# Where the last layer's weights are made ternary: sums on ScalarE and the nine passes on GpSimd instead of VectorE

## The chip, the cores and the metric

One Trainium2 chip, eight cores, one program on all of them. The tokens of two sequences (2 x 1024, width 256) are dealt to the cores: four cores per sequence, 256 tokens for each. Nothing is exchanged between the cores. The metric is the device time, in microseconds (us), of the slowest of the eight.

## The reference

```python
# x: (2, 1024, 256), cond: (2, 256)
h   = gru_like_scan(cond, x)                 # gated recurrence over 1024 steps
moe = top-2 of 14 experts on h:              # w1 (14,256,512), gelu, w2 (14,512,256)
x   = x + clip(h + moe, -100, 100)
E   = modulated 256x256 mix of x with cond   # weight, normalised by rsqrt of a row sum
# last layer: a feed-forward with three weights, INNER = 1024
def weight_quant(w):
    scale = 1 / clip(mean(abs(w)), 1e-5)
    return clip(round(w * scale), -1, 1) / scale
def act_quant(x): ...                        # 8-bit steps of each token's largest value
gate = silu(act_quant(E) @ weight_quant(w_gate).T)
up   = act_quant(E) @ weight_quant(w_up).T
x    = x + act_quant(gate * up) @ weight_quant(w_down).T
```

The three weights have 1024 x 256 values each; every core makes all three ternary for itself.

## The kernel before, in words

The kernel writes out each engine's instructions by hand, and semaphores order them. Three stages follow one another. First the recurrence (to about 132 us). Then the fourteen experts (about 132 to 229 us). Then the tail: the mix, the two rounds of quantised products and the store.

**The expert loop.** TensorE runs, for e = 0 to 13, `down(e)` (24 matmuls, line 482) and then `up(e + 2)` (24 matmuls, line 469), strictly in that order. ScalarE runs `hidden(e)`: Gelu of the two halves of `up(e)` (line 720), each followed by a half-precision copy (line 723). After that it runs `high`: two copies of the fp32 weights to fp16 (line 710). VectorE runs, for each e, `hidden_low(e + 1)` (line 1066, the rest of the hidden values), `low(e + 1, 1)` and `low(e + 3, 0)` (line 1070, the rest of two weight halves) and `accumulate(e)` (line 1140, two instructions that read PSUM). Each of the first three reads two operands of 128 x 1024 from SBUF; the two of `accumulate` read one operand from PSUM and one from SBUF.

The waits that matter: `down(e)` waits for `low(e, 1)` and for `hidden_low(e)`. `hidden(e)` waits for `hidden_low(e - 1)`, because the fp32 hidden values have one buffer. `up(e, 0)` waits for `low(e, 0)`.

**The last layer's weights** arrive as `l1_raw`, three pieces of 128 x 2048 fp32, by three DMAs that SyncE issues when the recurrence ends. In the kernel before, VectorE does all the work on them: `magnitudes(i)` (line 1107) after experts 5, 6 and 7; TensorE adds the sums over the partitions after `down(8)` (`weight_sums`, line 459); `weight_scales` makes three scales after expert 8; and nine passes `ternary(n)` (lines 1125, 1127, 1129), two of them after each of experts 8 to 11 and one after expert 12. For each of the three pieces the passes are: multiply by the scale and add a rounding constant; subtract the constant and take the smaller of it and 1; take the larger of it and -1 and write bf16 into `l1_q`. TensorE waits for all three pieces (`wq_made` at 3) after the mix matmuls (line 524) and before the transposes of the quantised activations (line 534).

GpSimd makes constants at the start, and between the recurrence and expert 2 it prepares the mix: lines 281, 282, 284 and 287. Then it has nothing to do.

Of the kernel before, what the change touches and what calls it, by code (L numbers as in the profile page):

```python
# [46 lines left out]
ROUND = 1.5 * 2.0 ** 23  # L47

F32, F16, BF16, I32 = mybir.dt.float32, mybir.dt.float16, mybir.dt.bfloat16, mybir.dt.int32
ALU, ACT = mybir.AluOpType, mybir.ActivationFunctionType  # L50
X, XY = mybir.AxisListType.X, mybir.AxisListType.XY
# [6 lines left out]
def build(nc, a):  # L58
    ctx = ExitStack()
    with ctx:  # L60
# [95 lines left out]
        l1_raw = pre[:].rearrange("p i g b c -> p (i g b c)").bitcast(F32).rearrange("p (i c) -> p i c", i=3)  # L156
        l1_q = cut(parts, 0, 3 * INNER * KD // 2).bitcast(BF16).rearrange("p (i c) -> p i c", i=3)
# [4 lines left out]
        wabs, wsum, wscale = (cut(room, 8330 + 4 * i, 3) for i in range(3))  # L162
# [96 lines left out]
        def _(pool):  # L259
# [26 lines left out]
            pool.wait_ge(s["pool_chain"], 5)  # L286
            g.tensor_tensor(dnorm[:], msum[:], mhalf[:], ALU.pow).then_inc(s["dnorm_made"], 1)

        @block.tensor
        def _(pe):  # L290
            mm = nc.tensor.matmul
# [164 lines left out]
            def weight_sums():  # L456
                pe.wait_ge(s["wabs_made"], 3)
                pe.wait_ge(s["gateT_copied"], 1)
                mm(p_wsum, ones[:], wabs[:], start=True, stop=True, skip_group_check=True).then_inc(s["wsum_made"], 1)

            def up(e, half):
                if half == 0 and e > 1:
                    pe.wait_ge(s["lo_made"], done_at[e, 0])
                if e > 1:
                    pe.wait_ge(s["hid32_made"], 2 * (e - 2) + half + 1)
                for f in (2 * half, 2 * half + 1):
                    for i, (part, states) in enumerate(((0, hT_hi), (1, hT_hi), (0, hT_lo))):
                        for k in range(KD):
                            last = mm(p_up[e % 2][half][:, f % 2 * TOK:(f % 2 + 1) * TOK], w1_part(e, part)[:, k, f * P:(f + 1) * P],  # L469
                                      states[:, k], start=(i + k == 0), stop=(i == 2 and k == KD - 1), skip_group_check=True)  # L470
                last.then_inc(s["up_made"], 1)

            def down(e):
                if e > 1:
                    pe.wait_ge(s["lo_made"], done_at[e, 1])
                pe.wait_ge(s["hid_made"], e + 1)
                if e > 1:
                    pe.wait_ge(s["acc_made"], NT * (e - 1))
                for t in range(NT):
                    for i, (values, part) in enumerate(((hid_hi, 0), (hid_hi, 1), (hid_lo, 0))):  # L480
                        for f in range(KF):
                            last = mm(p_dn(e, t), values[:, e % 2, f, t * P:(t + 1) * P], w2_part(e, part)[:, f],  # L482
                                      start=(i + f == 0), stop=(i == 2 and f == KF - 1), skip_group_check=True)
                    last.then_inc(s["dn_made"], 1)

            def turn_gates():
                pe.wait_ge(s["gate_made"], 1)
                for t in range(NT):
                    last = nc.tensor.transpose(p_small[0:NE, P + t * P:P + (t + 1) * P], gate[:, t], ident[:])
                last.then_inc(s["gateT_made"], 1)  # L490

            def base():
                pe.wait_ge(s["gateT_copied"], 1)
                for t in range(NT):
                    mm(p_base[:, t * D:(t + 1) * D], gateT[:, t * P:(t + 1) * P], b2_sb[:], start=True, stop=True, skip_group_check=True)
                    for k in range(KD):
                        last = mm(p_base[:, t * D + k * P:t * D + (k + 1) * P], hT_all[:, k, t * P:(t + 1) * P], ident_h[:],
                                  start=False, stop=True, skip_group_check=True)
                last.then_inc(s["base_made"], 1)
# [6 lines left out]
            up(1, 1)  # L506
            for e in range(NE):
                down(e)
                if e == 8:
                    weight_sums()  # L510
                if e == 1:
                    turn_gates()
                if e + 2 < NE:
                    up(e + 2, 0)
                if e == 1:
                    base()
                if e + 2 < NE:
                    up(e + 2, 1)
# [43 lines left out]
        def _(act):  # L562
            A = nc.scalar.activation
# [140 lines left out]
            def high(e, which):  # L704
                act.wait_ge(ld_e[e], 16)
                if which:
                    act.wait_ge(s["dn_made"], NT * (e - 1))
                else:
                    act.wait_ge(s["up_made"], 2 * (e - 1))
                A(w_part(e, which, 0), w_raw(e, which), ACT.Copy, scale=W_SCALE).then_inc(s["hi_made"], 1)  # L710

            def hidden(e):
                for half in range(2):
                    act.wait_ge(s["up_made"], 2 * e + half + 1)
                    if e:
                        act.wait_ge(s["hid_made"], e)
                    if e > 1:
                        act.wait_ge(s["dn_made"], NT * (e - 1))
                    for f in (2 * half, 2 * half + 1):
                        A(hid[:, f], p_up[e % 2][half][:, f % 2 * TOK:(f % 2 + 1) * TOK], ACT.Gelu, bias=b1_sb[:, e, f:f + 1],  # L720
                          scale=1.0 / PRE_SCALE).then_inc(s["gelu_made"], 1)
                    act.wait_ge(s["gelu_made"], KF * e + 2 * half + 2)
                    A(hid_hi[:, e % 2, 2 * half:2 * half + 2], hid[:, 2 * half:2 * half + 2], ACT.Copy).then_inc(s["hid32_made"], 1)  # L723
# [13 lines left out]
            for e in range(2, NE):  # L737
                hidden(e)
                if e == 2:
                    act.wait_ge(s["gateT_made"], 1)  # L740
                    A(gateT, p_small[0:NE, P:P + TOK], ACT.Copy).then_inc(s["gateT_copied"], 1)
                high(e, 1)
                if e + 2 < NE:
                    high(e + 2, 0)

            act.wait_ge(s["x_chain"], NT + 4)
            act.wait_ge(s["pool_chain"], 5)
# [19 lines left out]
        def _(dve):  # L767
            V = nc.vector
# [206 lines left out]
            with dve.Fori(0, bodies):  # L975
# [17 lines left out]
                for n in range(DELTA, END):  # L993
# [14 lines left out]
                    if n == DELTA + 2:  # L1008
                        V.tensor_reduce(moved_3[:], d_h[:, DELTA // NBL % 2, NBL - 1], XY, ALU.max,
                                        apply_absolute_value=True).then_inc(s["worst_s"], 1)  # L1010
# [91 lines left out]

            chained(V.tensor_scalar(gate_dn[:], gate[:], 1.0 / W_SCALE, None, ALU.mult))

            def magnitudes(i):

                V.tensor_reduce(wabs[:, i:i + 1], l1_raw[:, i], X, ALU.add, apply_absolute_value=True).then_inc(s["wabs_made"], 1)

            def weight_scales():

                dve.wait_ge(s["wsum_made"], 1)
                V.tensor_scalar(wsum[:], p_wsum, 1.0 / (INNER * D), 1e-5, ALU.mult, ALU.max).then_inc(s["wsc_made"], 1)
                dve.wait_ge(s["wsc_made"], 1)
                V.reciprocal(wscale[:], wsum[:]).then_inc(s["wsc_made"], 1)

            def ternary(n):

                i, stage_ = n // 3, n % 3
                w = l1_raw[:, i]
                if n == 0:  # L1120
                    dve.wait_ge(s["wsc_made"], 2)
                if stage_:
                    dve.wait_ge(s["wq_chain"], 2 * i + stage_)
                if stage_ == 0:
                    V.tensor_scalar(w, w, wscale[:, i:i + 1], ROUND, ALU.mult, ALU.add).then_inc(s["wq_chain"], 1)
                elif stage_ == 1:
                    V.tensor_scalar(w, w, ROUND, 1.0, ALU.subtract, ALU.min).then_inc(s["wq_chain"], 1)
                else:
                    V.tensor_scalar(l1_q[:, i], w, -1.0, None, ALU.max).then_inc(s["wq_made"], 1)


            hidden_low(1)
            low(3, 0)
# [14 lines left out]
            for e in range(1, NE):  # L1148
                if e + 1 < NE:
                    hidden_low(e + 1)  # L1150
                    low(e + 1, 1)
                if e + 3 < NE:
                    low(e + 3, 0)
                if e == 1:
                    dve.wait_ge(s["base_made"], 1)
                    V.tensor_copy(acc.rearrange("p n d -> p (n d)"), p_base[:, 0:NT * D]).then_inc(s["base_taken"], 1)
                    dve.wait_ge(s["base_taken"], 1)
                    accumulate(0)
                accumulate(e)
                if e in (5, 6, 7):  # L1160
                    if e == 5:
                        dve.wait_ge(s["ld_l1"], 16 * 3)
                    magnitudes(e - 5)
                if e == 8:
                    weight_scales()
                if 8 <= e <= 12:
                    for n in range(2 * (e - 8), min(2 * (e - 7), 9)):
                        ternary(n)

            for t in range(NT):  # L1170
                dve.wait_ge(s["mix_made"], t + 1)
# [117 lines left out]
```

## Time and profile before

| | |
|---|---|
| median of 3 runs | 252.79 us (252.78 to 254.8) |
| the profiled execution's own time | 255.76 us |
| span of its slowest core (core 2) | 253.5 us |
| spans of the eight cores | 248.8 to 253.5 us |
| busy on core 2, share of the span | TensorE 79%, VectorE 77%, ScalarE 65%, GpSimd 3% |

The busy shares are averages over three stages with different limits, so they say little about a change in one stage. The profiled execution spent 2.3 us outside the span of its slowest core, and it was 3.0 us longer than the median of the runs.

### The profile page before, as it was taken

The numbers are of one execution on the slowest core, as the hardware profiler recorded it, in microseconds if no ns is written. First come the engines' busy times: TensorE is split into PE (matmuls) and PEld (weight loads), VectorE is DVE, ScalarE is ACT, GpSimd is POOL, SyncE is SP. The second block draws the span as 40 slices with busy tenths as digits, with TensorE's granted clock in tenths as the row PEclk, the third lists the DMA queues.
The fourth block names the chain that finished last, engine by engine and source line by source line (L and its number), as shares of the span: only waits on it lengthen the run. The fifth ranks groups of instructions, "written<-read, shape, count | busy, mean of one in ns | idle before, by whom it ended". The sixth has DMA issues, their size and how long they took to land.

```text
span 253.5 us, 4567 instructions; the slowest of 8 cores (248.8 to 253.5 us)
## 1 busy us (share of the span) xinstructions
PE 199.8 (79%) x1397; PEld 149.2 (59%) x1398; DVE 196.0 (77%) x356; ACT 164.3 (65%) x307; POOL 6.8 (3%) x21
## 2 busy tenths in 40 slices
PE   0385799994999967755349799999999999964834
PEld 0283466663888834423137676888888888742322
DVE  0067789999798999999946737666999999996392
ACT  3236878882988887764658875677777777610640
POOL 5000000000000000000003020000000000000000
PEclk9999999999999999999957988888888888888675
DMA  5999920000492000000008995445100000000001
GB/s 159 260 322 353 332 98 0 3 1 0 133 261 109 0 1 0 3 0 0 1 4 229 282 310 175 143 129 171 61 0 0 3 0 4 1 0 0 0 0 41
DMA packets 4946, 22.75 MB, mean 90 GB/s; under 512 B 1198, under 2 KB 1596, under 8 KB 2748
## 3 DMA queue, kind: packets, MB, share of 16 engines
q1 hardware_dynamic: 4492, 22.47, 28.4%
q8 instruction: 11, 0.18, 0.3%
q14 instruction: 11, 0.09, 0.1%
q10 hardware_dynamic: 432, 0.01, 0.1%
HBM read 22.21 MB, written 0.26 MB: 89 GB/s over the span
## 4 chain that ended last, share of the span: by engine, by line
PE 55%; DVE 17%; issue 12%; ACT 10%; DMA 4%; DVEq 1%; ACTq 1%; PEldq 0%
PE bank L300 17%; PE bank L482 16%; PE bank L469 14%; DMA real<-in_real 4%; PE bank L295 3%; ACT room L627 2%; DVE room L920 2%; ACT room L720 1%; PE bank L383 1%; DVE room L995 1%; DVE room L926 1%; DVE room L1066 1%; DVE state L840 1%; DVE room L1204 1%; PE bank L414 1%
## 5 line engine op out<-in xcount | busy, mean ns | idle before, releaser
L482 PE MATMUL bank<-w_split_sb,room 128*128 128x256 f16 x336 | 46.0, 303 | 4.2 <-DVE w_split_sb L1070 2.3
L482 PEld LDWEIGHTS bank<-w_split_sb,room 128*128 128x128 f16 x336 | 35.9, 108 | 12.4 <-issue 5.3
L300 PE MATMUL bank<-parts 128*128 128x256 f16 x192 | 29.0, 307 | 14.4 <-ACT parts L577 7.0
L469 PE MATMUL bank<-hT_hi,w_split_sb 128*128 128x256 f16 x224 | 39.4, 307 | 0.0
L627 ACT ACTIVATE room<-bank,vb_act 128x256 f32<-128x256 f32 x72 | 30.2, 475 | 13.3 <-PE bank L300 13.0
L720 ACT ACTIVATE room<-bank,b_sb 128x256 f32<-128x256 f32 x56 | 23.4, 467 | 17.6 <-PE bank L469 14.8
L300 PEld LDWEIGHTS bank<-parts 128*128 128x128 f16 x192 | 20.5, 109 | 19.6 <-issue 15.6
L300 PE MATMUL bank<-room,parts 128*128 128x256 f16 x144 | 21.5, 272 | 8.0 <-DVE room L1000 8.0
L469 PEld LDWEIGHTS bank<-hT_hi,w_split_sb 128*128 128x128 f16 x224 | 24.5, 110 | 5.0
L295 PE MATMUL bank<-pre,ident_in 128*128 128x512 f16 x72 | 23.8, 385 | 4.4 <-DVE room L926 4.4
L1066 DVE TENSOR_TENSOR room<-room 128x1024 f16<-128x1024 f32 x14 | 17.1, 1221 | 11.0 <-ACT room L723 11.0
L469 PE MATMUL bank<-hT_lo,w_split_sb 128*128 128x256 f16 x112 | 24.5, 305 | 0.0
L300 PEld LDWEIGHTS bank<-room,parts 128*128 128x128 f16 x144 | 13.4, 97 | 17.8 <-issue 11.7
L300 PE MATMUL bank<-state,parts 128*128 128x256 f16 x160 | 23.5, 278 | 0.0
L1070 DVE SCALAR_TENSOR_TENSOR w_split_sb<-main,w_split_sb 128x1024 f16<-128x1024 f32 x16 | 19.2, 1219 | 1.5 <-ACT w_split_sb L710 1.5
L840 DVE TENSOR_TENSOR_SCAN state<-keep,taken 128x515 f16<-128x515 f16 x16 | 19.6, 1228 | 0.1
L723 ACT ACTIVATE room<-room 128x512 f16<-128x512 f32 x28 | 17.6, 630 | 2.6
L300 PEld LDWEIGHTS bank<-state,parts 128*128 128x128 f16 x160 | 16.0, 100 | 5.1 <-issue 0.6
L710 ACT ACTIVATE w_split_sb<-main 128x1024 f16<-128x1024 f32 x16 | 16.3, 1040 | 0.0
L920 DVE TENSOR_TENSOR_SCAN room<-room 128x515 f32<-128x515 f32 x12 | 14.7, 1227 | 0.7
L469 PEld LDWEIGHTS bank<-hT_lo,w_split_sb 128*128 128x128 f16 x112 | 12.3, 110 | 2.6
L1140 DVE SCALAR_TENSOR_TENSOR room<-bank,room 128x256 f32<-128x256 f32 x28 | 12.2, 477 | 0.7 <-PE bank L482 0.5
(181 smaller groups left out, 285.5 us busy)
## 6 DMA issues: line engine op xcount, KB each, us to landing
main<-in_w SPq DMA_DIRECT2D x10, 1024.0 KB, 10.9
head<-in_w SPq DMA_DIRECT2D x4, 1024.0 KB, 8.3
head<-in_pairs SPq DMA_DIRECT2D x5, 512.0 KB, 9.3
pre<-in_wgT SPq DMA_DIRECT2D x1, 1024.0 KB, 13.1
pre<-in_wuT SPq DMA_DIRECT2D x1, 1024.0 KB, 15.7
pre<-in_wdT SPq DMA_DIRECT2D x1, 1024.0 KB, 19.2
head<-in_uw SPq DMA_DIRECT2D x1, 768.0 KB, 13.4
x_res<-in_x_res SPq DMA_DIRECT2D x1, 256.0 KB
```

Of the source, the lines that this page charges most:

```text
L295: mm(sums(gt, n)[:], weights[:], pre[:, part, gt, n % NBL], start=(part == pieces[0]), stop=True, skip_group_check=True)
L300: last = mm(sum_m(gt, n, m), weights[:, gt, k, m * P:(m + 1) * P], values[:, k], start=(first and k + m == 0), stop=True, skip_group_check ...
L469: last = mm(p_up[e % 2][half][:, f % 2 * TOK:(f % 2 + 1) * TOK], w1_part(e, part)[:, k, f * P:(f + 1) * P], states[:, k], start=(i + k == ...
L482: last = mm(p_dn(e, t), values[:, e % 2, f, t * P:(t + 1) * P], w2_part(e, part)[:, f], start=(i + f == 0), stop=(i == 2 and f == KF - 1), ...
L627: last = A(values[:, n % of, m], sum_m(gt, n, m), ACT.Tanh, bias=vb_act[:, gt * KD + m:gt * KD + m + 1], scale=0.5 / SUM_SCALE)
L710: A(w_part(e, which, 0), w_raw(e, which), ACT.Copy, scale=W_SCALE).then_inc(s["hi_made"], 1)
L720: A(hid[:, f], p_up[e % 2][half][:, f % 2 * TOK:(f % 2 + 1) * TOK], ACT.Gelu, bias=b1_sb[:, e, f:f + 1], scale=1.0 / PRE_SCALE).then_inc(s ...
L723: A(hid_hi[:, e % 2, 2 * half:2 * half + 2], hid[:, 2 * half:2 * half + 2], ACT.Copy).then_inc(s["hid32_made"], 1)
L840: V.tensor_tensor_scan(flat(state16[:, n % NBL])[:, 0:SPAN], flat(keep16[:, n % 3])[:, 0:SPAN], flat(taken16[:, n % 2])[:, 0:SPAN], 0.0, A ...
L920: V.tensor_tensor_scan(flat(state32[:, n % NBL])[:, 0:SPAN], flat(keep[:, n % 3])[:, 0:SPAN], flat(taken[:, n % 2])[:, 0:SPAN], 0.0, ALU.m ...
L1066: V.tensor_tensor(hid_lo[:, e % 2], hid, hid_hi[:, e % 2], ALU.subtract).then_inc(s["hid_made"], 1)
L1070: V.scalar_tensor_tensor(out=w_part(e, which, 1), in0=w_raw(e, which), scalar=W_SCALE, in1=w_part(e, which, 0), op0=ALU.mult, op1=ALU.subt ...
```

## The change

ScalarE sums the magnitudes: at the end of its work for experts 3, 4 and 5 it makes one pass `Abs` with an accumulated sum over one piece, and throws the values into `l1_q`, which is rewritten later. TensorE adds the sums over the partitions after `down(6)` and not after `down(8)`. VectorE makes the three scales after expert 6 and no longer touches the weights. GpSimd waits for the scales and then makes the nine passes one after the other; the second and third pass of a piece wait for the pass before them.

```diff
+            pool.wait_ge(s["ld_l1"], 16 * 3)
+            pool.wait_ge(s["wsc_made"], 2)
+            for i in range(3):
+                w = l1_raw[:, i]
+                g.tensor_scalar(w, w, wscale[:, i:i + 1], ROUND, ALU.mult, ALU.add).then_inc(s["wq_chain"], 1)
+                pool.wait_ge(s["wq_chain"], 2 * i + 1)
+                g.tensor_scalar(w, w, ROUND, 1.0, ALU.subtract, ALU.min).then_inc(s["wq_chain"], 1)
+                pool.wait_ge(s["wq_chain"], 2 * i + 2)
+                g.tensor_scalar(l1_q[:, i], w, -1.0, None, ALU.max).then_inc(s["wq_made"], 1)
...
             for e in range(NE):
                 down(e)
-                if e == 8:
+                if e == 6:
                     weight_sums()
...
                 high(e, 1)
                 if e + 2 < NE:
                     high(e + 2, 0)
+                if e in (3, 4, 5):
+                    if e == 3:
+                        act.wait_ge(s["ld_l1"], 16 * 3)
+
+                    A(l1_q[:, e - 3], l1_raw[:, e - 3], ACT.Abs, accum_out=wabs[:, e - 3:e - 2]).then_inc(s["wabs_made"], 1)
...
                 accumulate(e)
-                if e in (5, 6, 7):
-                    if e == 5:
-                        dve.wait_ge(s["ld_l1"], 16 * 3)
-                    magnitudes(e - 5)
-                if e == 8:
+                if e == 6:
                     weight_scales()
-                if 8 <= e <= 12:
-                    for n in range(2 * (e - 8), min(2 * (e - 7), 9)):
-                        ternary(n)
```

The four parts stand in the program of GpSimd, of TensorE, of ScalarE and of VectorE, in this order. The functions `magnitudes` and `ternary` go. Nothing else is changed.

## Rows read from the trace of the kernel before

**Rows 1.** Busy time by engine, cores 2 and 7; columns PE, PEld, DVE, ACT, POOL, clock, DMA.

```profile
160.00:225.00 65.00, 63.13 (x481) 51.88 (x479) 57.83 (x64) 46.41 (x78) 0.00 (x0) 0.81 0.16 50
...
160.00:225.00 65.00, 55.50 (x495) 48.02 (x493) 60.61 (x67) 45.91 (x79) 0.00 (x0) 0.99 0.15 50
```

**Rows 2.** The same columns on core 2, ten microseconds in the loop's middle.

```profile
190.00:200.00 10.00, 10.00 (x80) 8.33 (x78) 10.00 (x10) 7.09 (x12) 0.00 (x0) 0.81 0.01 2
```

**Rows 3.** Waits on core 2, 155 to 232 us: total, times, longest (us).

```profile
PE bank L482 <- DVE w_split_sb L1070: 2.3, 1, 2.3
```

**Rows 4.** Waits on core 7, 165 to 226 us.

```profile
PE bank L482 <- DVE w_split_sb L1070: 8.3, 6, 2.8
...
PE bank L459 <- DVE room L1107: 1.2, 1, 1.2
```

**Rows 5.** Timeline of TensorE, core 2: down(8), (10), (12), (13), transposes.

```profile
194.29 3.33 PE L482 MATMUL bank<-w_split_sb,room 128*128 128x256 f16 x24
...
207.06 3.32 PE L482 MATMUL bank<-w_split_sb,room 128*128 128x256 f16 x24
...
219.82 3.31 PE L482 MATMUL bank<-w_split_sb,room 128*128 128x256 f16 x24
225.40 3.31 PE L482 MATMUL bank<-w_split_sb,room 128*128 128x256 f16 x24 [2.27 <-DVE w_split_sb L1070]
...
234.56 0.55 PE L534 MATMUL bank<-ident_bf,main 128*128 128x128 bf16 x4 [2.81 <-DVE main L1188]
```

**Rows 6.** VectorE's instructions on the last layer's weights, durations in ns (min/median/max).

```profile
L1107 DVE TENSOR_REDUCE room<-pre x3: 2276/2276/2276, 181.7 to 194.5; 128x1 f32<-128x2048 f32 x3
L1125 DVE TENSOR_SCALAR pre<-pre,room x3: 1276/1280/1286, 201.4 to 220.2; 128x2048 f32<-128x2048 f32 x3
```

**Rows 7.** Timeline of VectorE, core 2: accumulate(6), hidden_low(8) and two low, last low.

```profile
187.29 0.87 DVE L1140 SCALAR_TENSOR_TENSOR room<-bank,room 128x256 f32<-128x256 f32 x2
...
190.27 1.22 DVE L1066 TENSOR_TENSOR room<-room 128x1024 f16<-128x1024 f32 x1
191.41 2.35 DVE L1070 SCALAR_TENSOR_TENSOR w_split_sb<-main,w_split_sb 128x1024 f16<-128x1024 f32 x2
...
223.82 1.22 DVE L1070 SCALAR_TENSOR_TENSOR w_split_sb<-head,w_split_sb 128x1024 f16<-128x1024 f32 x1
```

**Rows 8.** Timeline of ScalarE, core 2: a table load, experts 6 and 13.

```profile
135.14 1.28 ACT L720 ACT_TABLE_LOAD   x1 [0.99 <-PE bank L469]
...
174.20 0.84 ACT L720 ACTIVATE room<-bank,b_sb 128x256 f32<-128x256 f32 x2 [1.27 <-PE bank L469]
...
219.40 0.63 ACT L723 ACTIVATE room<-room 128x512 f16<-128x512 f32 x1
...
221.51 1.04 ACT L710 ACTIVATE w_split_sb<-head 128x1024 f16<-128x1024 f32 x1
```

**Rows 9.** GpSimd's instructions by form, core 2: busy us, mean ns.

```profile
L281 POOL TENSOR_SCALAR room<-mixw,cond_col 128x256 f32<-128x256 f32 x2 | 1.0, 482 | 128.6 <-DVEq L1050 128.5
...
L271 POOL TENSOR_SCALAR ident_in<-ident 128x128 f16<-128x128 f32 x1 | 0.6, 558 | 0.1
...
L261 POOL MEMSET ident<- 128x128 f32 x1 | 0.2, 204 | 0.4 <-POOLq L1279 0.4
...
L274 POOL MEMSET round_up<- 128x1 f32 x1 | 0.1, 98 | 0.0
```

**Rows 10.** Timeline of GpSimd and VectorE, core 2, where both are at work.

```profile
134.18 1.26 POOL L282 TENSOR_TENSOR room<-mix_rows,cond_bc 128x512 f32<-128x512 f32 x1
...
134.81 0.67 DVE L1080 TENSOR_TENSOR room<-room 128x28 f32<-128x28 f32 x1
...
135.87 0.19 DVE L1082 TENSOR_TENSOR room<-room 128x28 f32<-128x28 f32 x1
...
145.12 1.22 DVE L1070 SCALAR_TENSOR_TENSOR w_split_sb<-main,w_split_sb 128x1024 f16<-128x1024 f32 x1
145.78 0.64 POOL L284 TENSOR_SCALAR room<-room 128x2 f32<-128x2 f32 x1 [10.35 <-ACT room L736]
```

More of the change, by code:

```diff
@@ L1103, in _ @@
             chained(V.tensor_scalar(gate_dn[:], gate[:], 1.0 / W_SCALE, None, ALU.mult))
-            def magnitudes(i):
-                V.tensor_reduce(wabs[:, i:i + 1], l1_raw[:, i], X, ALU.add, apply_absolute_value=True).then_inc(s["wabs_made"], 1)
             def weight_scales():
@@ L1114, in weight_scales @@
                 V.reciprocal(wscale[:], wsum[:]).then_inc(s["wsc_made"], 1)
[L1116 to L1129, printed above, removed]
             hidden_low(1)
```

## The prediction

> **What bounds the kernel now.** I read first the spans and granted clocks of all cores, then the busy time by engine in the expert loop, then the waits there, and last the timeline of each engine around the instructions that move. In the loop there are two kinds of core [rows 1]. Core 2, the slowest, has a granted clock of 0.81 (towards the upper of TensorE's two levels, 2.4 GHz), and TensorE is busy for 63.1 of 65 us. Core 7 has 0.99, and TensorE is busy for only 55.5 of 65, while VectorE has 60.6. So core 2 is held by TensorE and core 7 by VectorE. In the middle of the loop, on core 2, both are full [rows 2]. The waits say the same: on core 2 TensorE waits once for VectorE, 2.3 us before down(13) [rows 3]; on core 7 six times, 8.3 us, and 1.2 us more for the magnitude sums [rows 4]. On core 2 an expert takes TensorE half of 207.06 - 194.29, or 6.3 us [rows 5]; VectorE's own part of it is 0.87 + three times 1.14 (the two low of 2.35 us stand 1.14 apart, 1.22 each), or 4.3 us [rows 7].
>
> **What VectorE loses.** Three sums of 2.28 us and nine passes of at most 1.28 us [rows 6], together 6.8 + 11.5 = 18.3 us. On core 2 most of it lay beside full matmuls, so only the end of the loop can gain. There down(13) waits for the last low, which ends at 223.82 + 1.22 = 225.04 [rows 7] behind ternary passes. Without them the chain begins when up(13) ends and down(12) starts, 219.82 [rows 5]: Gelu and copy 0.84 + 0.63, ~0.1 to start [rows 8], hidden_low 1.14, low 1.22. That ends at 223.8, so the gain is **1.2 us**, and TensorE still waits for 1.1 us. On core 7 the 8.3 + 1.2 us of waits would go but for such an end.
>
> **What ScalarE gains.** 1024 elements take 1.04 us and 512 take 0.63 [rows 8], so 2048 take 1.04 + 2 x 0.41 = 1.86, with the reading of the sum about 2.0 us. ScalarE is idle for 1.27 us ahead of an expert [rows 8], so at experts 3 to 5 it falls behind by 0.7 us each, about 2 at most, and makes it up at the next experts. I cost this at nothing on core 2. The cover is VectorE: it carried 2.28 us more in the same place at experts 5 to 7 without TensorE waiting there [rows 3, 6]. If that cover is gone it costs up to 2 us. On core 7 an expert takes ScalarE nearly as long as TensorE (45.9 us busy beside 55.5 [rows 1]), so there I put it at 3 us of the six. The sums are made long before down(6), and the matmul of weight_sums only moves. SyncE's DMAs are not moved; ScalarE's new wait for them, with high and hidden queued behind it, comes at expert 3, five experts' work after they were issued, and I cost it at nothing.
>
> **What GpSimd gains.** Nine passes over 2048 elements, none of which the trace shows. The nearest row is a two-operation pass with one pointer over 256 elements, 0.482 us [rows 9]. If all of it grows with size, 2048 take 3.86 us. From below: memset grows by (204 - 98) / 127 = 0.83 ns an element [rows 9]; at that rate the row has 0.27 us fixed, and 2048 take 0.27 + 1.70 = 1.97. With memset's fixed 0.1 us instead, the slope is 1.5 ns and a pass takes 3.2 us. I take **2.6 us**, the middle of 1.97 and 3.2. The last pass of a piece has one operation; its nearest row takes 0.558 for 128 elements [rows 9], which in proportion would be 8.9 us, its upper bound.
> The Trainium skill (GPSIMD Engine Reference, Performance versus the Vector engine) gives 769 ns for 512 elements of a one-input loop at its best, from which I estimate 3.1 us for 2048. With that price the sum below would be 4 us higher.
>
> GpSimd begins when the scales are made: accumulate(6) ends at 187.29 + 0.87 = 188.2 [rows 7], and two small instructions of 0.2 us follow, as in the row of 0.19 [rows 10]: 188.6. Alone, nine passes would end at 188.6 + 23.4 = 212, and the transposes that need them come at 234.56 [rows 5]. So there are 22 us to spare, if nothing stands between the two engines.
>
> But something does. While GpSimd ran a tensor-tensor of 1.26 us from 134.18, a VectorE tensor-tensor of 28 elements took 0.67 us, and ended at 135.48, 0.04 after GpSimd's end at 135.44; an equal one with GpSimd quiet took 0.19 [rows 10]. And when GpSimd's pass over two elements began at 145.78 within a VectorE low (145.12 to 146.34), it took 0.64 and ended 0.08 after that low [rows 10], while 256 elements had taken 0.48 [rows 9]. Each waited for the other's whole instruction.
> The Trainium skill (SBUF — State Buffer, SBUF: two separate sides) states this as a lock: a VectorE instruction with two inputs in SBUF and a GpSimd instruction that reads SBUF hold one port pair in turn, each for its whole length. The rows agree, 0.67 against 0.19.
>
> hidden_low and both low read two operands in SBUF; accumulate reads only one. So each expert has three VectorE instructions that can't run beside a pass, and TensorE waits for two of the three. **The step that decides is the order in which the two get their turn.** I take it as one by one: between two low GpSimd, which is already waiting, comes in. Then one instruction of VectorE and one pass take 1.14 + 2.6 = 3.74 us, three of them 11.2 us, where TensorE needs 6.3 for an expert. The eighth instruction from then on is low(10, 1), for which down(10) waits: hidden_low(8) and two low, three for expert 9, then hidden_low(10) and low(10, 1). It ends at 188.6 + 8 x 3.74 = 218.5. down(10) began at 207.06 [rows 5]: **11.4 us late**. Accumulate runs beside a pass. The ninth pass follows at once, ends near 221, and from then on VectorE is free; TensorE needs as long as before from down(10) to the end, less the 1.2 us. Sum: +11.4 - 1.2 = **+10.2 us** on core 2.
> By the same sum 1.97 us a pass gives +5.1, 3.86 gives +20.3, and 3.86 with the third passes at 8.9 gives +30. On core 7 the same turns take the same time, and the waits that it loses after expert 10 make it some 2 to 3 us less.
>
> The profiled execution took 255.76 us and would take 266.0. The median of the runs was 3.0 us below it, which makes **263.0**.
>
> **Rivals.**
> *VectorE keeps its turn* (0.20). If back-to-back instructions of VectorE let no pass in, GpSimd gets one pass per expert, in the 6.3 - 3.4 = 2.9 us that VectorE leaves. For this speaks that the rows show no case of both waiting; against it, that the low start 1.14 us apart, each after the one before is done. Then six passes fit before the last low, the other three (7.8 us) end near 232, still ahead of 234.56, and delay the sums of the residual after down(13) by up to 2 us: 252.5 to 255. With passes of 3.86 us or more each hidden_low comes 1 us or more late, six times, and the passes end after the transposes: up to +13 us, 266.
>
> *Passes with one input don't exclude VectorE* (0.19). The row in which VectorE waits is of a GpSimd instruction with two inputs; that for one input has two elements. Then GpSimd is done by 212 to 223. Core 2 gains 1.2 us (251.6); if no core is held at 0.81, core 7's kind sets the time and gains 9.5 less 1.1 that remains at down(13) less 3 on ScalarE, about 5 us: 247 to 248.
>
> *ScalarE is what is late* (0.06). If Abs needs another table than Gelu, two loads of 1.28 us [rows 8] per pass make each 4.6 us long, 3.3 us beyond the idle time, 10 us in all over experts 3 to 5. It decides once the lateness passes the 2 us of cover: about +7, 260. Against it: Gelu and copy follow each other in this loop without a load.
>
> **How the numbers follow.** One by one has 0.55, and all its prices are above +1%. A measurement of this kernel can tell 1% (2.5 us) from no change, so same is 250.3 to 255.3. Of the second case 0.12 is same and 0.08 slower; of the third 0.08 same and 0.11 faster; the fourth is slower. Faster 0.11, same 0.20, slower 0.69. The range goes from 251, which leaves out the third case's faster part, to 275, which takes in passes of 3.86 us (273) and leaves out the longest third passes (0.06). The likeliest case alone is 257 to 275.
>
> **What would show it.** On the slowest core between 188 and 225 us: GpSimd's passes in turn with line 1066 and 1070, both with recorded durations of 3 to 4 us or idle time between them; TensorE waiting for line 1070 before down(8) to down(10), 2, 7 and 11 us late; no lateness added after the ninth pass. ScalarE: three passes of 1.9 us, no table load. down(13) waits for about 1 us. I am wrong if line 1066 and 1070 keep their 1.22 us beside passes (third case), if passes come only after accumulate (second), or if a pass takes much less than 2 us or more than 4.

## The result, and the profile after

The changed kernel takes 268.49 us (median of 4 runs, 268.06 to 269.23); the kernel before took 253.8 beside it (4 runs, 252.78 to 256.75). The ratio is **1.0591, 95% interval 1.0522 to 1.0659**: slower by 5.9%, some 15 us. Ratios with an interval compare the undisturbed executions of both kernels, so they differ a little from the ratio of the medians. The forecast was 263.0, or +10.2. The profiled execution took 268.06 us; its slowest core is now core 5 with 266.4.

The busy time of core 5 and core 7 in the expert loop, with the columns of [rows 1] (TensorE, its weight loads, VectorE, ScalarE, GpSimd, granted clock, share of DMA):

```profile
160.00:225.00 65.00, 52.03 (x444) 43.96 (x442) 55.73 (x48) 46.91 (x78) 36.16 (x8) 0.95 0.14 50
...
160.00:225.00 65.00, 53.63 (x440) 44.91 (x438) 54.24 (x47) 46.11 (x77) 37.05 (x8) 0.89 0.14 50
```

No core is held at 0.81 in this execution: over all eight the loop's clock is 0.89 or 0.95. TensorE is far from full. The engine that now sets the pace starts only at 188 us, so this window hides it. From 188 to 238 us, on core 5, GpSimd is busy for 48.5 of 50 us, with what it waits for VectorE's instructions counted in (VectorE's 48.3 count its own waits for the passes):

```profile
188.00:238.00 50.00, 33.30 (x257) 26.58 (x255) 48.32 (x28) 24.24 (x41) 48.54 (x9) 0.89 0.00 1
```

TensorE waits for `low`, and ScalarE (second line) for `hidden_low` (core 5, 160 to 250 us, total, times, longest):

```profile
PE bank L493 <- DVE w_split_sb L1086: 16.9, 7, 5.0
...
ACT room L731 <- DVE room L1082: 14.0, 3, 6.9
```

Lines 1082 and 1086 are now `hidden_low` and `low`, 1136 is `accumulate`, 493 is `down`, and 294, 296 and 298 are the three passes of a piece. [Rows 4] had 8.3 us in six waits on a core of this kind. The timeline of TensorE on core 5, `down` of experts 5 to 13, shows where:

```profile
174.51 2.78 PE L493 MATMUL bank<-w_split_sb,room 128*128 128x256 f16 x24 [1.22 <-DVE w_split_sb L1086]
...
181.19 2.78 PE L493 MATMUL bank<-w_split_sb,room 128*128 128x256 f16 x24 [1.28 <-DVE w_split_sb L1086]
...
186.56 2.78 PE L493 MATMUL bank<-w_split_sb,room 128*128 128x256 f16 x24
...
196.94 4.13 PE L493 MATMUL bank<-w_split_sb,room 128*128 128x256 f16 x24 [4.97 <-DVE w_split_sb L1086]
...
204.43 2.78 PE L493 MATMUL bank<-w_split_sb,room 128*128 128x256 f16 x24 [0.74 <-DVE w_split_sb L1086]
...
213.84 4.22 PE L493 MATMUL bank<-w_split_sb,room 128*128 128x256 f16 x24 [4.01 <-DVE w_split_sb L1086]
...
221.36 2.78 PE L493 MATMUL bank<-w_split_sb,room 128*128 128x256 f16 x24 [0.68 <-DVE w_split_sb L1086]
...
230.76 4.29 PE L493 MATMUL bank<-w_split_sb,room 128*128 128x256 f16 x24 [4.01 <-DVE w_split_sb L1086]
237.34 4.41 PE L493 MATMUL bank<-w_split_sb,room 128*128 128x256 f16 x24 [2.29 <-DVE room L1136]
```

The same core in the kernel before began `down` of experts 5, 6, 7, 8, 10, 12 and 13 at 171.64, 176.88, 182.99, 189.37, 203.02, 216.19 and 221.77. So it is late by 2.9, 4.3, 3.6, 7.6, 10.8, 14.6 and 15.6 us; it was already 1.25 us late at down(3), before anything changed. The lateness does not stop at expert 10.

Why VectorE is late: six of GpSimd's nine passes, and VectorE's instructions beside the first four (core 5).

```profile
188.06 1.97 POOL L294 TENSOR_SCALAR pre<-pre,room 128x2048 f32<-128x2048 f32 x1 [38.53 <-DVE room L1126]
190.19 7.86 POOL L296 TENSOR_SCALAR pre<-pre 128x2048 f32<-128x2048 f32 x1 [0.16 <-POOL pre L294]
198.21 5.37 POOL L298 TENSOR_SCALAR parts<-pre 128x2048 bf16<-128x2048 f32 x1 [0.16 <-POOL pre L296]
203.56 3.40 POOL L294 TENSOR_SCALAR pre<-pre,room 128x2048 f32<-128x2048 f32 x1
...
224.04 7.87 POOL L296 TENSOR_SCALAR pre<-pre 128x2048 f32<-128x2048 f32 x1 [0.15 <-POOL pre L294]
232.06 5.48 POOL L298 TENSOR_SCALAR parts<-pre 128x2048 bf16<-128x2048 f32 x1 [0.15 <-POOL pre L296]
```

```profile
188.81 2.30 DVE L1082 TENSOR_TENSOR room<-room 128x1024 f16<-128x1024 f32 x1 [0.92 <-ACT room L734]
191.03 6.65 DVE L1086 SCALAR_TENSOR_TENSOR w_split_sb<-main,w_split_sb 128x1024 f16<-128x1024 f32 x2
197.60 0.86 DVE L1136 SCALAR_TENSOR_TENSOR room<-bank,room 128x256 f32<-128x256 f32 x2
198.39 4.54 DVE L1082 TENSOR_TENSOR room<-room 128x1024 f16<-128x1024 f32 x1
202.85 2.35 DVE L1086 SCALAR_TENSOR_TENSOR w_split_sb<-main,w_split_sb 128x1024 f16<-128x1024 f32 x2
205.12 0.87 DVE L1136 SCALAR_TENSOR_TENSOR room<-bank,room 128x256 f32<-128x256 f32 x2
```

What took 1.22 us in [rows 7], or 2.35 for two, has recorded durations of 2.30, 6.65 for two, and 4.54. `hidden_low` from 188.81 ends 1.08 us after the first pass's end (190.03): it waited for it and then ran. The pair of `accumulate`, which reads one operand from PSUM, keeps its time: 0.86 us across the change from one pass to the next, and 0.87 us from 205.12, beside the pass of multiply and add that ends at 206.96.

TensorE follows GpSimd from here on. On core 5 the second pass of the third piece starts 33.85 us after that of the first (224.04 and 190.19), and down(12) starts 33.82 us after down(8). So one piece's three passes let two experts through in 16.9 us, where before down(10) began 13.65 us after down(8) (203.02 and 189.37).

The sums on ScalarE are three of 1.89 to 1.90 us, with no table load.

### The profile page after: what moved, and what is told of

It is laid out like the page before. It is cut to its first block, busy times and chain, and to the rows that moved or that the text cites. A ratio compares the mean times of both kernels' runs of the same rounds, so it can differ in the third digit from the quotient of the medians.

```text
span 266.4 us, 4572 instructions; the slowest of 8 cores (261.1 to 266.4 us)
## 1 busy us (share of the span) xinstructions
PE 194.1 (73%) x1398; PEld 145.2 (54%) x1398; DVE 204.1 (77%) x344; ACT 168.6 (63%) x313; POOL 55.3 (21%) x30
## 4 chain that ended last, share of the span: by engine, by line
PE 36%; DVE 22%; ACT 19%; issue 17%; DMA 4%; ACTq 1%; DVEq 1%; PEldq 0%
PE bank L311 16%; PE bank L493 7%; ACT room L731 5%; PE bank L480 4%; DVE room L1082 4%; DMA real<-in_real 4%; ACT w_split_sb L721 3%; PE bank L306 3%; DVE w_split_sb L1086 3%; ACT room L638 2%; ACT parts L760 2%; DVE room L936 1%; DVE room L1136 1%; PE bank L394 1%; DVE room L1011 1%
## 5 line engine op out<-in xcount | busy, mean ns | idle before, releaser
L493 PE MATMUL bank<-w_split_sb,room 128*128 128x256 f16 x336 | 44.9, 297 | 21.3 <-DVE w_split_sb L1086 16.9
L311 PE MATMUL bank<-parts 128*128 128x256 f16 x192 | 30.2, 316 | 14.1 <-ACT parts L588 6.6
L1082 DVE TENSOR_TENSOR room<-room 128x1024 f16<-128x1024 f32 x14 | 25.9, 1852 | 13.3 <-ACT room L734 13.3
L480 PE MATMUL bank<-hT_hi,w_split_sb 128*128 128x256 f16 x224 | 34.9, 280 | 0.0
L1086 DVE SCALAR_TENSOR_TENSOR w_split_sb<-main,w_split_sb 128x1024 f16<-128x1024 f32 x16 | 32.1, 2023 | 0.8 <-ACT w_split_sb L721 0.8
L480 PEld LDWEIGHTS bank<-hT_hi,w_split_sb 128*128 128x128 f16 x224 | 22.6, 102 | 3.1
L296 POOL TENSOR_SCALAR pre<-pre 128x2048 f32<-128x2048 f32 x3 | 23.6, 7864 | 0.5 <-POOL pre L294 0.5
L480 PE MATMUL bank<-hT_lo,w_split_sb 128*128 128x256 f16 x112 | 22.1, 280 | 0.0
L294 POOL TENSOR_SCALAR pre<-pre,room 128x2048 f32<-128x2048 f32 x3 | 8.8, 2926 | 38.5 <-DVE room L1126 38.5
L298 POOL TENSOR_SCALAR parts<-pre 128x2048 bf16<-128x2048 f32 x3 | 16.2, 5403 | 0.5 <-POOL pre L296 0.5
## 6 DMA issues: line engine op xcount, KB each, us to landing
pre<-in_wgT SPq DMA_DIRECT2D x1, 1024.0 KB, 11.5
```

The source lines that it names most:

```text
L296: g.tensor_scalar(w, w, ROUND, 1.0, ALU.subtract, ALU.min).then_inc(s["wq_chain"], 1)
L298: g.tensor_scalar(l1_q[:, i], w, -1.0, None, ALU.max).then_inc(s["wq_made"], 1)
L311: last = mm(sum_m(gt, n, m), weights[:, gt, k, m * P:(m + 1) * P], values[:, k], start=(first and k + m == 0), stop=True, skip_group_check ...
L1082: V.tensor_tensor(hid_lo[:, e % 2], hid, hid_hi[:, e % 2], ALU.subtract).then_inc(s["hid_made"], 1)
L1086: V.scalar_tensor_tensor(out=w_part(e, which, 1), in0=w_raw(e, which), scalar=W_SCALE, in1=w_part(e, which, 0), op0=ALU.mult, op1=ALU.subt ...
```

## The experiments

The ratios are to runs of the kernel before on the same chip.

**Each half alone.** `e1_sums_only` takes the nine passes off GpSimd, with its two waits for them, and back to VectorE with the old function `ternary`:

```diff
-                g.tensor_scalar(w, w, wscale[:, i:i + 1], ROUND, ALU.mult, ALU.add).then_inc(s["wq_chain"], 1)
...
+                if 8 <= e <= 12:
+                    for n in range(2 * (e - 8), min(2 * (e - 7), 9)):
+                        ternary(n)
```

> The sums on ScalarE at experts 3 to 5 and the early scales stay; the nine passes go back to VectorE, two after each of experts 8 to 11 and one after 12, as in the kernel before. Theory A (the passes on GpSimd and VectorE's two-operand instructions exclude each other, and this is the whole loss): TensorE's only new waits are the 2.5 us before down(5) and down(6) that ScalarE's sums cost, VectorE is rid of 6.8 us, and the kernel is 0 to 4 us faster than before. Theory B (the sums crowd ScalarE, and much of the loss is there): slower than before by 2.5 us or more, with ScalarE still late after expert 8.

Measured: **0.9952 (0.9916 to 0.9987)**, 259.75 against 261.28 us. In the profiled execution on that chip every core had a granted clock of 0.84 to 0.85, and TensorE's one wait of over half a microsecond from down(3) to down(13) is the last, 1.8 us before down(13). So the 2.5 us expected before down(5) and down(6) did not show; on core 2 of `e6_passes_early` below, which is not held at 0.81 and also has the sums on ScalarE, they are there (1.21 and 1.28 us), and nothing more comes of them. Theory A holds; B falls.

`e2_passes_only` leaves the passes on GpSimd and gives the sums back:

```diff
-                    A(l1_q[:, e - 3], l1_raw[:, e - 3], ACT.Abs, accum_out=wabs[:, e - 3:e - 2]).then_inc(s["wabs_made"], 1)
...
+                if e in (3, 4, 5):
...
+                    V.tensor_reduce(wabs[:, e - 3:e - 2], l1_raw[:, e - 3], X, ALU.add, apply_absolute_value=True).then_inc(s["wabs_made"], 1)
```

> The other half alone: the magnitudes are summed by VectorE again, now after experts 3, 4 and 5 so that the scales come after expert 6 as in the changed kernel; the nine passes stay on GpSimd. Theory A: TensorE waits for VectorE's low as in the changed kernel (about 5, 4 and 4 us before three of the down), and the time is that of the changed kernel less up to 3 us: 265 to 269. Theory B: most of the loss goes with the sums on ScalarE: below 260.

Measured: **1.0508 (1.0469 to 1.0546)**; in the profiled execution, whose clocks differ from core to core, TensorE's longest waits for low are 5.05, 3.87 and 3.86 us on core 0 (clock 0.92) and up to 3.1 us on the slowest, core 6 (0.84). The passes alone make the loss. The absolute time, 274.21, was above what either theory gave, since this chip ran the kernel before in 261.28 and not in 253.

**What a pass takes by itself.** `e3_quiet_forms` (`low` is cut in the same way; of the passes the third piece is shown):

```diff
+                few = slice(0, 8 if e >= 8 else TOK)
+                V.tensor_tensor(hid_lo[:, e % 2, :, few], hid[:, :, few], hid_hi[:, e % 2, :, few], ALU.subtract).then_inc(s["hid_made"], 1)
...
+                    g.tensor_scalar(w, w, one, 1.0, ALU.mult, ALU.min).then_inc(s["wq_chain"], 1)
...
+                    g.tensor_scalar(w, w, -1.0, ROUND, ALU.max, ALU.add).then_inc(s["wq_chain"], 1)
...
+                    g.tensor_scalar(l1_q[:, i], w, ROUND, None, ALU.subtract).then_inc(s["wq_made"], 1)
```

> What a pass takes by itself, and what decides it. From expert 8 on VectorE's hidden_low and low are cut to 8 columns per block (the rest of their output is left out), so almost nothing on VectorE reads two operands while GpSimd works. The three pieces take three spellings of the same function: the first as in the change; the second with per-partition constants in place of numbers; the third clips first: (multiply, min 1), (max -1, add the rounding constant), (subtract it). Theory A1 (the recorded 7.9 and 5.4 us hold a wait for VectorE's instructions): 2.0, about 4.8 and about 4.2 us in the first piece. Theory A2 (GpSimd is that slow by itself): 2.0, 7.9 and 5.4. If min and max are the slow part, the third piece takes more in its first pass and less in its last; if numbers in place of pointers are, the second piece is three times 2.0.

Measured on the slowest core (durations in ns; lines 299 to 303 the first piece, 305 to 309 the second with per-partition constants, 311 to 315 the third):

```profile
L299 POOL TENSOR_SCALAR pre<-pre,room x1: 1973/1973/1973, 193.9 to 193.9; 128x2048 f32<-128x2048 f32 x1
L301 POOL TENSOR_SCALAR pre<-pre x1: 7098/7098/7098, 196.1 to 196.1; 128x2048 f32<-128x2048 f32 x1
L303 POOL TENSOR_SCALAR parts<-pre x1: 5367/5367/5367, 203.3 to 203.3; 128x2048 bf16<-128x2048 f32 x1
L305 POOL TENSOR_SCALAR pre<-pre,room,round_up x1: 2043/2043/2043, 208.7 to 208.7; 128x2048 f32<-128x2048 f32 x1
L307 POOL TENSOR_SCALAR pre<-pre,round_up,ones x1: 7231/7231/7231, 210.9 to 210.9; 128x2048 f32<-128x2048 f32 x1
L309 POOL TENSOR_SCALAR parts<-pre,minus x1: 5432/5432/5432, 218.3 to 218.3; 128x2048 bf16<-128x2048 f32 x1
L311 POOL TENSOR_SCALAR pre<-pre,room x1: 7157/7157/7157, 223.7 to 223.7; 128x2048 f32<-128x2048 f32 x1
L313 POOL TENSOR_SCALAR pre<-pre x1: 7097/7097/7097, 231.1 to 231.1; 128x2048 f32<-128x2048 f32 x1
L315 POOL TENSOR_SCALAR parts<-pre x1: 5366/5366/5366, 238.3 to 238.3; 128x2048 bf16<-128x2048 f32 x1
```

Multiply and add takes 2.0 us; the three other pairs 7.1 to 7.2; one operation alone, max or subtract, 5.4. Pointers or numbers make no difference beyond 0.13 us. So the length follows the pair of operations, and the 7.9 and 5.4 of the changed kernel are almost all GpSimd's own (A2; A1 falls). What VectorE's instructions did meanwhile, on the same core (here 1105 is `low`, 1100 `hidden_low`, 1159 the clip of the residual):

```profile
196.42 4.18 DVE L1105 SCALAR_TENSOR_TENSOR w_split_sb<-main,w_split_sb 128x8 f16<-128x8 f32 x1 [0.47 <-ACT w_split_sb L738]
...
201.84 0.19 DVE L1100 TENSOR_TENSOR room<-room 128x32 f16<-128x32 f32 x1 [0.37 <-ACT room L751]
...
203.67 3.32 DVE L1105 SCALAR_TENSOR_TENSOR w_split_sb<-main,w_split_sb 128x8 f16<-128x8 f32 x1 [0.78 <-ACT w_split_sb L738]
...
232.19 6.11 DVE L1159 TENSOR_SCALAR room<-room 128x256 f32<-128x256 f32 x1
...
242.73 1.10 DVE L1159 TENSOR_SCALAR room<-room 128x256 f32<-128x256 f32 x1
```

A two-operand instruction that came early in the pass of 7.10 us (from 196.07) was held until 200.60, 4.5 us into it; one that came at 201.84, the pass still running to 203.17, took its ordinary 0.19. In the pass of 5.37 us (from 203.33) the hold ended at 207.0, 3.7 us into it. So the exclusion covers about the first two thirds of the slow forms, not their whole length. The last two rows, the clip, read one operand in SBUF. The first was held until 238.30, just past the end of the pass from 231.05 (238.15). The second ended at 243.83, just past the next pass (243.68). With the residual's sum, held between them, this made TensorE wait 9.4 us in the tail. The time of this kernel, 270.15, is hence no bound for anything.

**Shorter holds.** `e4_quarters` (the three steps on each quarter, each waiting for the one before):

```diff
+                for c in range(4):
+                    cols = slice(c * 512, (c + 1) * 512)
+                    w, n = l1_raw[:, i, cols], 4 * i + c
...
```

> The changed kernel with each pass of 2048 elements cut into four of 512 (36 instructions, piece by piece, each quarter through its three steps). Theory A with a hold for the whole instruction: no VectorE instruction waits longer than one quarter, about 1.2 us in place of 4.4, so TensorE's waits before the down fall from 4 to 5 us to below 2 each; the passes end later, because VectorE's back-to-back instructions come between more often. The time is 255 to 262. If GpSimd holds its port over consecutive instructions, or the sum of its work decides, the waits stay and the time is 267 or more.

Measured: **1.0595 (1.0551 to 1.0639)**, as slow as the change on its own chip, but elsewhere. GpSimd's instructions (ns, min/median/max), and TensorE's two waits that matter, from the slowest core:

```profile
L296 POOL TENSOR_SCALAR pre<-pre,room x12: 692/730/2145, 193.3 to 251.0; 128x512 f32<-128x512 f32 x12
L298 POOL TENSOR_SCALAR pre<-pre x12: 1937/1937/1941, 194.1 to 251.9; 128x512 f32<-128x512 f32 x12
L300 POOL TENSOR_SCALAR parts<-pre x12: 1497/1498/2547, 196.2 to 253.9; 128x512 bf16<-128x512 f32 x12
```

```profile
PE bank L547 <- POOL parts L300: 19.4, 1, 19.4
...
PE bank L495 <- DVE w_split_sb L1088: 1.9, 1, 1.9
```

The waits for low are down to one of 1.9 us: the hold per instruction was their cause. But 36 instructions come to more than nine, they end at 255.4, and TensorE's transposes (line 547) wait 19.4 us for them. So my expectation for the waits was right and that for the time wrong; the last alternative, the sum of GpSimd's work, gives the time.

**The order of turns.** `e7_nine_fast`:

```diff
-                g.tensor_scalar(w, w, ROUND, 1.0, ALU.subtract, ALU.min).then_inc(s["wq_chain"], 1)
+                g.tensor_scalar(w, w, 1.0, -ROUND, ALU.mult, ALU.add).then_inc(s["wq_chain"], 1)
...
-                g.tensor_scalar(l1_q[:, i], w, -1.0, None, ALU.max).then_inc(s["wq_made"], 1)
+                g.tensor_scalar(l1_q[:, i], w, 1.0, 0.0, ALU.mult, ALU.add).then_inc(s["wq_made"], 1)
```

> The changed kernel with all nine passes in the fast form (multiply, add); the clipping to -1 and 1 is left out. Nine passes of 2.0 us in place of 2.0, 7.1 and 5.4. Theory turn by turn (the prediction's): a pass between any two of VectorE's two-operand instructions, 8 x (1.97 + 1.14) us up to down(10): about 5 us slower than the kernel before, 1.02. Theory VectorE keeps its turn: a pass starts only when VectorE pauses, no pass between the two low, TensorE's waits below 1.5 us each: 0.99 to 1.005.

Measured: 260.25 us (4 runs, 259.12 to 261.91) against 255.91 (252.83 to 257.39), some 1.7% above by the medians; the runs don't give an interval. What decides is the order on core 2 (0.81 in the loop), the two passes and the two low of expert 8:

```profile
190.31 2.67 POOL L296 TENSOR_SCALAR pre<-pre 128x2048 f32<-128x2048 f32 x1 [0.16 <-POOL pre L294]
193.14 2.67 POOL L298 TENSOR_SCALAR parts<-pre 128x2048 bf16<-128x2048 f32 x1 [0.16 <-POOL pre L296]
```

```profile
191.15 2.90 DVE L1086 SCALAR_TENSOR_TENSOR w_split_sb<-main,w_split_sb 128x1024 f16<-128x1024 f32 x1
...
193.97 2.90 DVE L1086 SCALAR_TENSOR_TENSOR w_split_sb<-main,w_split_sb 128x1024 f16<-128x1024 f32 x1
```

The first low waited for the pass from 190.31 (to 192.98) and ended at 194.05; the second, queued right behind it, waited for the pass from 193.14 (to 195.81) and ended at 196.87. That is turn by turn. The rule that VectorE keeps its turn falls, for a pass that stands ready. In the changed kernel two cases on core 5 went the other way: the passes from 203.56 and 220.49 did not get in between two low, and took 3.40. Each had been sent out 0.7 us after the first low began; in e7 the pass was sent 0.16 us after. By the recorded starts the pass stood ahead of the second low both times, so the order of these starts doesn't decide. First come, first served would fit if VectorE asks for the second low between 0.16 and 0.7 us into the first; no row shows when it asks, and this stays open.

**The change again, and two repairs,** on one chip. `e8_change_again` is unaltered.

> The changed kernel unaltered, beside the three others on one chip, so that all are compared with the same runs of the kernel before. 1.045 to 1.06 of it; TensorE's waits of 4 to 5 us before down(8), down(10) and down(12), and its granted clock at 0.50 for some 3 us after each.

Measured: **1.0525 (1.0404 to 1.0647)**. Its slowest core, core 0, had 0.81 from 160 to 188 us, as core 2 before, so its `down` of experts 8, 10, 12 and 13 answer to [rows 5]:

```profile
196.85 5.28 PE L493 MATMUL bank<-w_split_sb,room 128*128 128x256 f16 x24 [2.82 <-DVE w_split_sb L1086]
...
214.16 3.31 PE L493 MATMUL bank<-w_split_sb,room 128*128 128x256 f16 x24 [2.23 <-DVE w_split_sb L1086]
...
230.41 4.53 PE L493 MATMUL bank<-w_split_sb,room 128*128 128x256 f16 x24 [2.94 <-DVE w_split_sb L1086]
236.90 4.62 PE L493 MATMUL bank<-w_split_sb,room 128*128 128x256 f16 x24 [1.97 <-DVE w_split_sb L1086]
```

Late by 2.6, 7.1, 10.6 and 11.5 us, without a wait from down(3) to down(7). At down(3) it had been 0.6 us ahead (162.19 against 162.79), so the change costs it 0.6 more than these. The waits were up to 2.9 us on this core, not the 4 to 5 that I expected, and after the wait of 2.23 us before down(10) the clock did not fall (0.81 from 214.2 to 217.5 us). On core 4 of the same execution, which is not held (0.95 from 160 to 225 us), the waits were as expected, 4.97, 4.02 and 4.04 us. Both cores end alike, with spans of 266.4 and 266.3 us.

`e5_fast_pass_only` leaves GpSimd the form that is fast and gives VectorE the other six passes; `e6_passes_early` gives VectorE all nine, one expert earlier (above the dots e5, below e6):

```diff
+                for n in {8: (0,), 9: (1, 2), 10: (3, 4), 11: (5,)}.get(e, ()):
+                    ternary(n)
...
+                if 7 <= e <= 11:
+                    for n in range(2 * (e - 7), min(2 * (e - 6), 9)):
+                        ternary(n)
```

> Sums on ScalarE as in the change; GpSimd makes only the first pass of each piece (multiply, add: 2.0 us where the other two forms take 7.1 and 5.4), VectorE the other six, one after expert 8, two after 9 and 10, one after 11. If the passes' length is what costs, TensorE waits for no low longer than about 1.5 us from expert 8 on, and the time is that of the kernel with the sums alone or up to 1 us below it (0.99 to 1.00 of the kernel before). If any pass beside VectorE costs a turn in TensorE's path, it is 2 us or more above that.

> Sums on ScalarE, GpSimd idle, all nine passes on VectorE but one expert earlier than in the kernel before: two after each of experts 7 to 10, one after 11, so that none stands ahead of the last low. By the prediction's sum for the loop's end this gains about 1.2 us on a core held at 0.81: 0.990 to 0.996 of the kernel before. If the loop's end isn't set by those passes, it is level with the kernel that has the sums alone (0.995).

Measured: e5 **0.9955 (0.9892 to 1.0017)**, three waits for low of at most 1.5 us, 4.0 in all, on its slowest core, and seven of at most 1.8 us, about 8.5 in all, on the cores that are not held, much as [rows 4] had; e6 **0.9964 (0.9911 to 1.0017)**. Neither is told apart from the kernel before, nor from e1, which ran on another chip. With the three short passes the loss is gone; whether an earlier end of VectorE's passes gains anything in the kernel's time stays open. The only version whose interval lies below the kernel before is e1, by half a per cent.

## Why the prediction came out as it did

The direction and the range held, and so did the first half of the mechanism: GpSimd's passes and VectorE's two-operand instructions exclude each other, and that is the whole loss (e1, e2, e5). +10.2 us was forecast for a core held at 0.81. On such a core, core 0 of e8, the mix begins 12.5 us late (241.35 against 228.87 on core 2 before): 7.1 us up to down(10), where 11.4 were forecast, and 5.4 after it, where -1.2 was. About 15 us were measured between the medians on the first chip.

That the amount came out near is luck, by terms that missed in opposite directions: passes priced too low, and turns counted too many. By the prediction's own rule of turns, the measured prices would give 188.6 + 8 x 1.14 + 38.0 for the first eight passes, or 235.7: down(10) 28.6 us late.

**VectorE's gain: 0.75 us and not 1.2, and none in the changed kernel.** In the changed kernel the passes still stand beside the last low (the ninth runs from 232.06, the last low to 236.89), so nothing was gained. In e6, which takes every pass away from there, core 7 is held at 0.81 and shows the size (line 484 is `down`):

```profile
225.01 3.31 PE L484 MATMUL bank<-w_split_sb,room 128*128 128x256 f16 x24 [1.51 <-DVE w_split_sb L1077]
```

TensorE's wait before down(13) is 1.51 us in place of 2.27 [rows 5], and from down(12) to the mix it takes 8.30 us in place of 9.05. The time of the whole kernel can't tell that from nothing.

**ScalarE: right.** On core 2's kind nothing was booked, and e8's core at 0.81 waits for nothing before expert 8. On the other kind 3 us: core 5 waits 1.22 + 1.28 us before down(5) and down(6). A pass takes 1.9 us against 1.86 worked out.

**Exclusion: right that it decides, wrong in its length.** Each waits for the other, as the rows of 0.67 and 0.64 us had said [rows 10]; `accumulate` waits for none. But "each waited for the other's whole instruction" fails for the slow forms: 4.5 of 7.1 us, 3.7 of 5.4. The Trainium skill (SBUF — State Buffer, SBUF: two separate sides) states that whichever of the two starts first holds the shared ports for its whole instruction. The passes of 2 us agree with this length, and so does the clip, held to the pass's end; for two-operand instructions beside the slow passes the trace differs, and the trace decides.

**Turn by turn: right where a pass stands ready.** e7 shows it between two low, and eight passes had run by down(10). Its size is near: by the prediction's sum, 1.97 us a pass make down(10) 6.4 us late, and on core 2 of e7 it began at 211.55 against 207.06, 4.5 late, with no lateness added after (down(13) 3.9 late). In the changed kernel the turns are fewer: the slow passes leave two low room in their last third, so at down(10) only the fifth pass was under way, not the eighth done.

**The price of a pass: the step that failed.** 2.6 us for each was taken. The first form takes 1.97, which was the lower bound to the hundredth; the second 7.10, beyond the 3.86 that its bound allowed; the third 5.37. A pass of more than 4 us was one of the signs that the prediction had set for being wrong. The row taken for all of them multiplies twice; that it has two operations and a tile of the same type, as the second form has, says nothing of the price. And the row for a single operation, 0.558 us for 128 elements [rows 9], agrees and was kept only as a bound: e4 and e3 give that form (5.37 - 1.50) / 1536 = 2.5 ns an element and 0.2 us fixed, so 0.53 us for 128. Nine passes alone take 43 us, not 23.4. The estimate by the Trainium skill (GPSIMD Engine Reference, Performance versus the Vector engine), 3.1 us, lies between the forms and fits none. Its 769 ns for 512 elements stand against 0.73, 1.94 and 1.50 us in e4, of which the first is near.

**When it ends: wrong.** The ninth pass was to end near 221, with no lateness added after. It ended at 237.5, and lateness grew to the last expert: on e8's core 0 7.1 us at down(10), 11.5 at down(13).

**Not priced: the granted clock, which the next waits hid.** After the longest waits TensorE's clock falls to its lower level of 1.2 GHz. Core 5 after the wait of 4.97 us before down(8), in three stretches (columns as in [rows 1]):

```profile
197.00:199.00 2.00, 2.00 (x10) 1.36 (x11) 2.00 (x4) 0.00 (x0) 1.84 (x2) 0.50 0.00 0
199.00:200.00 1.00, 1.00 (x8) 0.75 (x6) 1.00 (x1) 0.00 (x0) 1.00 (x1) 0.63 0.00 0
200.00:201.00 1.00, 1.00 (x11) 0.90 (x10) 1.00 (x1) 0.00 (x0) 1.00 (x1) 1.00 0.00 0
```

So down(8), (10) and (12) take 4.13, 4.22 and 4.29 us in place of 2.78: 4.3 us together. But this is not on top of the waits. Behind each of the three TensorE waits for VectorE again, 0.74 us before down(9), 0.68 before down(11) and 2.29 before down(13), so faster matmuls would have waited longer there: GpSimd's passes set the pace. From down(8) to down(12) core 5 takes 33.82 us and e8's core 0, held at 0.81 before its first wait, 33.56. Only down(13), with no such wait behind it, pays (4.41 us), and it had paid before too (4.45 us after its wait of 2.80).

Of the rivals, VectorE keeping its turn is refuted as a rule by e7, no exclusion by the VectorE instructions held beside the passes, and lateness on ScalarE by e1 and e2. A slip in the prediction's sums, half of 12.77 us given as 6.3 and not 6.4, changes none of this.

## What to carry to other kernels

Before moving work to GpSimd, price the very pair of operations from a row of its own, fixed part and slope, and take a row that looks odd as a price and not as noise. Then ask which VectorE instructions read two operands in SBUF, because those queue behind the passes here, and try those that read one: `accumulate` was not held, the clip was. Cutting the passes shortens each wait but not GpSimd's sum. If GpSimd then runs without a gap, its passes set the pace of the loop, and what TensorE loses to a lower clock after a wait can vanish in the next one.

## What the runs showed of the hardware that was not expected

- GpSimd's tensor-scalar over 128 x 2048 fp32: multiply and add 1.97 us; subtract and min, multiply and min, max and add 7.1 to 7.2; one operation 5.4. Operands by pointer or by number: within 0.13 us.
- A VectorE instruction with two SBUF operands is held for the first 4.5 of 7.1 us of such a pass and runs freely beside the rest; one with a single SBUF operand (0.29 us for 128 x 256) was held to the pass's end, 6.11 us.
- The pass from 190.19, held up by `hidden_low` to about 191.1, took 7.86 us in place of 7.10, and that wait covers the 0.76 us: the two low that ran in its last third cost it nothing.
